# Three-tile adjacency chunks, a stacked remainder tile and written-out blocks in a graph layer with expert routing

### What is the reference?

```python
x = x + relu(adj @ (item_feat @ W_item.T + b_item) + layernorm(x) @ W_user.T + b_user)
z = layernorm(x)                      # 10000 x 128, adj is 10000 x 10000, float32
probs = softmax(z @ gate_w + gate_b)  # 8 experts
idx, prb = argmax(probs), max(probs)  # each token goes to one expert, position pos in its list
kept = pos < 1563                     # capacity of an expert
x = x + nan_to_num((relu(z @ w1[idx] + b1[idx]) @ w2[idx] + b2[idx]) * prb * kept)
```

### What does the change do?

- A chunk is three item tiles (128 x 1500), so there are 26 chunks and a remainder for each block instead of 39 and a remainder. The input is laid out so that a chunk's row is 6000 bytes, in one block of memory.
- The rings: six raw buffers of three tiles (was ten of two), four of `a_hi` and three of `a_lo` (was five each). Buffers are counted over the whole stream, by `order` and `freed`.
- The remainder's 16 rows are loaded three times, at partitions 0, 32 and 64: `a_rest` holds high, low, high, and `h_hi` holds high, high, low. One product stands for three.
- The 20 blocks are written out, so every wait is on a constant. The other work of a block stands at new chunk numbers: for instance the count product is after chunk 22 on TensorE and `place` after chunk 23 on VectorE (before: 30 and 32 of chunks two thirds as long).
- In block 0 the item features come in three buffers of three tiles, and the fills of the slot table are issued every third chunk.

```diff
-CT = 2
+CT = 3
 FULL = KT // CT
 CHUNKS = FULL + 1
-PER_ROW = 26
-RAW = 10
-SPLIT = 5
+RAW = 6
+HI = 4
+LO = 3
+STACK = 32
+RS = 3 * STACK
+ITM = 3
...
         h_hi = sb("h_hi", [P, (KT + 1) * D], f32r)
-        h_lo = sb("h_lo", [P, (KT + 1) * D], f32r)
+        h_lo = sb("h_lo", [P, KT * D], f32r)
         raw = [sb(f"raw{i}", [P, CT * U]) for i in range(RAW)]
-        raw_rest = sb("raw_rest", [P, U])
-        a_hi = [sb(f"a_hi{i}", [P, CT * U], f32r) for i in range(SPLIT)]
-        a_lo = [sb(f"a_lo{i}", [P, CT * U], f32r) for i in range(SPLIT)]
-        itm = [sb(f"itm{i}", [P, CT * P]) for i in range(4)]
+        raw_rest = sb("raw_rest", [RS, U])
+        a_hi = [sb(f"a_hi{i}", [P, CT * U], f32r) for i in range(HI)]
+        a_lo = [sb(f"a_lo{i}", [P, CT * U], f32r) for i in range(LO)]
+        a_rest = sb("a_rest", [RS, U], f32r)
+        itm = [sb(f"itm{i}", [P, CT * P]) for i in range(ITM)]
...
         def blocks(e, body):
 
 
-            body(0, 0)
-            body(1, 1)
-            with e.Fori(1, NB // 2) as i:
-                body(i * 2, 0)
-                body(i * 2 + 1, 1)
-
-        def tiles(c):
-            return CT if c < FULL else 1
-
-        def source(c):
-
-            return raw[c % RAW][:] if c < FULL else raw_rest[:]
+            for u in range(NB):
+                body(u, u % 2)
+
+        def order(u, c):
+
+            return u * FULL + c
+
+        def freed(u, c, ring):
+
+            v, b = divmod(order(u, c) - ring, FULL)
+            return v * CHUNKS + b + 1
 
         block = ctx.enter_context(nc.Block())
...
-                    if not (first and c < RAW):
-                        sp.wait_ge(lo_ready, u * CHUNKS + (c - RAW + 1))
-                    row, at = c * CT // PER_ROW, c * CT % PER_ROW
-                    sp.dma_start(raw[c % RAW][:], adj_main[u, row, :, at * U:(at + CT) * U]).then_inc(raw_full[c % RAW], 16)
-                    if c == 10:
+                    if order(u, c) >= RAW:
+                        sp.wait_ge(lo_ready, freed(u, c, RAW))
+                    sp.dma_start(raw[order(u, c) % RAW][:], adj_main[u, c]).then_inc(raw_full[order(u, c) % RAW], 16)
+                    if c == 7:
                         if first:
                             sp.wait_ge(zeroed, 1)
                         else:
                             sp.wait_ge(lo_ready, u * CHUNKS)
-                        sp.dma_start(raw_rest[0:REST, :], adj_rest[u, :, :]).then_inc(rest_full, 16)
...
+                        for i in range(3):
+                            sp.dma_start(raw_rest[i * STACK:i * STACK + REST, :], adj_rest[u, :, :]).then_inc(rest_full, 16)
...
             def split_high(u, c):
-                if c < FULL:
-                    loads = (FULL - c % RAW - 1) // RAW + 1
-                    act.wait_ge(raw_full[c % RAW], (u * loads + (c // RAW + 1)) * 16)
-                else:
-                    act.wait_ge(rest_full, (u + 1) * 16)
-                if not (type(u) is int and u == 0 and c < SPLIT):
-                    act.wait_ge(chunk_done, u * CHUNKS + (c - SPLIT + 1))
-                nc.scalar.activation(a_hi[c % SPLIT][:, 0:tiles(c) * U], source(c), ACT.Copy).then_inc(hi_ready, 1)
+                n = order(u, c)
+                act.wait_ge(raw_full[n % RAW], (n // RAW + 1) * 16)
+                if n >= HI:
+                    act.wait_ge(chunk_done, freed(u, c, HI))
+                nc.scalar.activation(a_hi[n % HI][:], raw[n % RAW][:], ACT.Copy).then_inc(hi_ready, 1)
+
+            def round_rest(u):
+                act.wait_ge(rest_full, (u + 1) * 48)
+                if not (type(u) is int and u == 0):
+                    act.wait_ge(chunk_done, u * CHUNKS)
+                nc.scalar.activation(a_rest[:], raw_rest[:], ACT.Copy).then_inc(hi_ready, 1)
...
-                for c in range(CHUNKS):
+                for c in range(FULL):
                     split_high(u, c)
-                    if first and c + 1 < CHUNKS:
+                    if first:
                         h_high(c + 1)
                     if c == 3 and not first:
                         relu(u - 1, 1 - par)
-                    if c == 13:
+                    if c == 10:
                         std_1(u)
                         if not first:
                             std_2(u - 1)
-                    if c == 23:
+                    if c == 18:
                         copy_xn1t(u)
-                    if c == 20 and not first:
+                    if c == 16 and not first:
                         copy_xn2t(u - 1)
-                    if c == 26 and not first:
+                    if c == 19 and not first:
                         exp_(u - 1)
+                round_rest(u)
 
             act.wait_ge(consts_in, 32)
             act.wait_ge(set_up, 1)
...
+                if c < FULL:
+                    n, at = CT * D, c * CT * D
+                    nc.vector.tensor_tensor(h_lo[:, at:at + n], ps_h[c % 2][:, 0:n], h_hi[:, at:at + n].bitcast(f32),
+                                            ALU.subtract).then_inc(hlo_ready, 1)
+                else:
+                    low = h_hi[2 * STACK:RS, KT * D:]
+                    nc.vector.tensor_tensor(low, ps_h[c % 2][2 * STACK:RS, 0:D], low.bitcast(f32),
+                                            ALU.subtract).then_inc(hlo_ready, 1)
 
             def split_low(u, c):
                 dve.wait_ge(hi_ready, u * CHUNKS + (c + 1))
-                n = tiles(c) * U
-                nc.vector.tensor_tensor(a_lo[c % SPLIT][:, 0:n], source(c), a_hi[c % SPLIT][:, 0:n].bitcast(f32),
+                n = order(u, c)
+                if n >= LO:
+                    dve.wait_ge(chunk_done, freed(u, c, LO))
+                nc.vector.tensor_tensor(a_lo[n % LO][:], raw[n % RAW][:], a_hi[n % HI][:].bitcast(f32),
                                         ALU.subtract).then_inc(lo_ready, 1)
+
+            def lower_rest(u):
+
+                dve.wait_ge(hi_ready, (u + 1) * CHUNKS)
+                low = a_rest[STACK:2 * STACK, :]
+                nc.vector.tensor_tensor(low, raw_rest[STACK:2 * STACK, :], low.bitcast(f32), ALU.subtract).then_inc(lo_ready, 1)
 
             def stats_1(u, par):
...
-                for c in range(CHUNKS):
+                for c in range(FULL):
                     split_low(u, c)
-                    if first and c + 1 < CHUNKS:
+                    if first:
                         h_low(c + 1)
-                    if c == 2:
+                    if c == 1:
                         stats_1(u, par)
-                    if c == 17:
+                    if c == 13:
                         norm_1(u, par)
                     if not first:
+                        if c == 7:
+                            add_x1(u - 1, 1 - par)
                         if c == 8:
-                            add_x1(u - 1, 1 - par)
-                        if c == 10:
                             stats_2(u - 1)
-                        if c == 15:
+                        if c == 11:
                             norm_2(u - 1)
+                        if c == 18:
+                            gate_shift(u - 1)
+                        if c == 20:
+                            softmax(u - 1)
+                        if c == 21:
+                            choose(u - 1)
+                            count_rows(u - 1)
+                        if c == 23:
+                            place(u - 1)
                         if c == 24:
-                            gate_shift(u - 1)
-                        if c == 27:
-                            softmax(u - 1)
-                        if c == 28:
-                            choose(u - 1)
-                        if c == 29:
-                            count_rows(u - 1)
-                        if c == 32:
-                            place(u - 1)
-                        if c == 33:
                             address(u - 1)
-                        if c == 34:
+                        if c == 25:
...
-                for k in range(tiles(c)):
+                for k in range(CT):
                     t = c * CT + k
-                    hi, lo = a_hi[c % SPLIT][:, k * U:(k + 1) * U], a_lo[c % SPLIT][:, k * U:(k + 1) * U]
+                    hi, lo = a_hi[order(u, c) % HI][:, k * U:(k + 1) * U], a_lo[order(u, c) % LO][:, k * U:(k + 1) * U]
                     wh, wl = h_hi[:, t * D:(t + 1) * D], h_lo[:, t * D:(t + 1) * D]
                     nc.tensor.matmul(acc[par][:], wh, hi, start=(t == 0), stop=False)
                     nc.tensor.matmul(acc[par][:], wh, lo, start=False, stop=False)
-                    last = nc.tensor.matmul(acc[par][:], wl, hi, start=False, stop=(t == KT))
+                    last = nc.tensor.matmul(acc[par][:], wl, hi, start=False, stop=False)
                 last.then_inc(chunk_done, 1)
+
+            def rest_product(u, par):
+
+                if type(u) is int and u == 0:
+                    pe.wait_ge(hlo_ready, CHUNKS)
```

(113 more changed lines are left out.)

### What did one profiled run look like?

How to read it: one execution, slowest core, us unless ns; L and a number is a source line. 1 busy time by engine, 2 the same in 40 slices (tenths; PEclk the granted TensorE clock), 3 DMA queues, 4 the chain that set the end, 5 groups by cost and what they waited for, 6 DMA issues and landing times. The chain is left out here.

```text
span 1476.9 us, 24369 instructions
## 1 busy us (share of the span) xinstructions
PE 1371.0 (93%) x6452; PEld 1132.4 (77%) x6452; DVE 1241.5 (84%) x2195; ACT 1058.1 (72%) x1353; POOL 275.2 (19%) x196
## 2 busy tenths in 40 slices
PE   6889999999999999999999999999999992899972
PEld 4668888888888888888788888888878882798861
DVE  5659999999999999999898999999899983688761
ACT  3547777787787777777777777777778771998840
POOL 0000201101001011011010110110110102188885
PEclk9999999999999999999999999999999996899995
DMA  9999999999999899999999999989999981555430
GB/s 285 291 310 392 328 387 348 341 387 337 334 395 336 334 396 328 359 371 324 356 327 368 354 342 385 350 325 408 322 351 395 324 322 30 151 156 161 136 111 15
DMA packets 162413, 453.08 MB, mean 307 GB/s; under 512 B 22148, under 2 KB 54943, under 8 KB 162341
## 3 DMA queue, kind: packets, MB, share of 16 engines
q1 hardware_dynamic: 152356, 444.33, 83.8%
q0 software_dynamic: 9984, 8.04, 1.9%
HBM read 428.15 MB, written 27.82 MB: 309 GB/s over the span
## 5 line engine op out<-in xcount | busy, mean ns | idle before, releaser
L246 ACT ACTIVATE a_hi<-raw 128x1000 fp32r<-128x1000 f32 x780 | 795.4, 1040 | 200.4 <-PE acc L551 171.3
L356 DVE TENSOR_TENSOR a_lo<-raw,a_hi 128x1000 fp32r<-128x1000 f32 x780 | 892.9, 1194 | 35.5 <-ACT a_hi L246 26.2
L549 PE MATMUL acc<-a_hi,h_hi 128*128 128x500 f32 x1580 | 639.7, 405 | 9.2 <-DVE a_lo L356 8.9
L550 PE MATMUL acc<-a_lo,h_hi 128*128 128x500 f32 x1580 | 615.7, 390 | 0.0
L551 PE MATMUL acc<-a_hi,h_lo 128*128 128x500 f32 x1580 | 615.5, 390 | 0.0
L549 PEld LDWEIGHTS acc<-a_hi,h_hi 128*128 128x128 f32 x1580 | 298.7, 189 | 81.9 <-DVE a_lo L356 23.3
L551 PEld LDWEIGHTS acc<-a_hi,h_lo 128*128 128x128 f32 x1580 | 298.2, 189 | 62.8
L550 PEld LDWEIGHTS acc<-a_lo,h_hi 128*128 128x128 f32 x1580 | 298.9, 189 | 57.5 <-issue 4.4
L624 POOL DMA_INDIRECT slots<-pay,slot_i x80 | 128.3, 1603 | 1121.8 <-DVE slot_i L470 921.0
L1008 POOL DMA_INDIRECT out<-res,natr x112 | 146.7, 1310 | 67.4 <-DVE res L896 40.9
L796 ACT ACTIVATE hr<-ps,wgt 128x336 f32<-128x336 f32 (+1 forms) x128 | 67.3, 599 | 5.0 <-PE ps L960 4.6
(11 more groups left out here) (113 smaller groups left out, 912.8 us busy)
## 6 DMA issues: line engine op xcount, KB each, us to landing
raw<-adj_main SPq DMA_DIRECT2D x780, 500.0 KB, 6.6
slots<-fill SPq DMA_DIRECT2D x8, 808.5 KB, 13.4
natr<-slots SPq DMA_DIRECT2D x8, 808.5 KB, 5.7
natx<-slots SPq DMA_DIRECT2D x7, 808.5 KB, 7.1
xin<-x_in SPq DMA_DIRECT2D x20, 250.0 KB
itm<-item_t SPq DMA_DIRECT2D x39, 128.0 KB, 8.2
y_all<-yt SPq DMA_DIRECT2D x16, 224.0 KB
out<-pay SPq DMA_DIRECT2D x12, 250.0 KB
```

The costliest lines, as they stand in the source:

```text
L246: nc.scalar.activation(a_hi[c % SPLIT][:, 0:tiles(c) * U], source(c), ACT.Copy).then_inc(hi_ready, 1)
L356: nc.vector.tensor_tensor(a_lo[c % SPLIT][:, 0:n], source(c), a_hi[c % SPLIT][:, 0:n].bitcast(f32), ALU.subtract).then_inc(lo_ready, 1)
L549: nc.tensor.matmul(acc[par][:], wh, hi, start=(t == 0), stop=False)
L550: nc.tensor.matmul(acc[par][:], wh, lo, start=False, stop=False)
```

### How fast was the old version?

| | |
|---|---|
| median of 3 runs | 1479.24 us (1478.13 to 1484.13) |
| the profiled execution, its span | 1478.92 us, 1476.9 us |
| mean granted TensorE clock | 0.969 |
| busy in the span: PE, PEld, DVE, ACT, POOL | 93%, 77%, 84%, 72%, 19% |
| PE busy, 100 to 1150 us | over 98% |
| PE busy, 0 to 50 and 50 to 100 us | 36.55 and 41.25 us, DMA at 286 and 293 GB/s |
| stream ends, experts begin | about 1225 us |
| one block of the stream, from one count product to the next (570.51 to 628.25) | 57.74 us |
| from one product to the next in a run (16 weight loads, 628.16 to 631.80) | 0.2275 us |
| ACT waiting for PE to free `a_hi`, 200 to 1100 us | 146.6 us |

### What was predicted before the run?

TensorE and VectorE were taken to bound the adjacency stream together. Holds (+1.7 us) less products (0.45) gave about +1.2 us a block, +23 over 19 blocks, with some 5 perhaps given back in block 0: 1494 us, range 1466 to 1508.

### Faster or slower?

Slower: a run takes 2.6% more time than it did.

The changed kernel takes 1518.15 us (median, 1514.71 to 1521.19) against 1480.38 us. The ratio to the kernel before is 1.0256, 95% interval 1.0227 to 1.0284: slower by 2.6%, 38 us.

What follows compares the result with a forecast made beforehand.

Steps and rivals of the forecast that it cites:

- The main cause: TensorE after the count product: with one chunk of three tiles in hand, holds of 2.3 us a block against 0.6.
- the sum: Per block: +1.7 us of holds and -0.45 of products, about +1.2 us, or +23 us over 19 blocks.
- The stacked remainder: Remainder of each block on TensorE: stacking removes two products, -0.45 us a block.
- The room for VectorE: VectorE's subtractions: chunks of 1500 columns at about 1.63 us each, so it gains 1.2 us of room a block.
- The step that failed: DMA of the adjacency stream: no cost was summed; only block 0's longer rows might give back some 5 us.
- The gain forecast for block 0: Block 0, bound by DMA: longer rows may give back some 5 us, an estimate no row prices.
- The late scatter: Scatter of rows to the experts' slots: an odd late one, some 5 us, may come or go.
- The strongest opposite case: VectorE's saved overhead keeps TensorE as well supplied as before: 0.45 + 0.6 us removed, 1459 us; faster overall given 0.23.
- Writing out the blocks: The loop over the twenty blocks: it costs nothing visible, so no term was summed for it.

### Why was the prediction right in its direction and too small?

- **The main cause was in the sum.** The prediction held that, with VectorE's placing only one chunk of three tiles ahead of the count product that it waits for, TensorE would wait 0.8, 0.3, 0.8 and 0.4 us at four places of a block, 2.3 in all. The trace has 0.75, 0.20, 0.97 and 0.41, again 2.3. The main cause of the slower kernel is this order of work, in which VectorE waits for the count product while TensorE has only one chunk of work in hand: with placing and addressing each moved one chunk later the changed kernel took 1483.3 us where it takes 1518.2, and with placing, addressing and slots one chunk earlier the old kernel took 1502.2 where it takes 1479. The first has 1.6 us less a block before the stores of x1 to the output begin, the second 1.4 us more.
- **The stacked remainder gave what was counted.** Two products fewer are 0.45 us of a block; the net of holds and products was put at +1.2 us a block and was +1.36 over the first eight periods (57.71 to 59.07), 24.5 us over the 18 block periods of the run.
- **The room for VectorE was a little smaller than counted, and bought nothing at the count.** The prediction gave VectorE 1.2 us of room a block from fewer and longer subtractions. Its own figures (26 chunks at 1.63 us for 39 at 1.11) give 0.9, and in the traces all its subtractions of chunks took 876.0 us for 892.9, 0.85 us a block less. VectorE waits longer for the count, 2.63 us for 1.91, because of the order: in the old kernel with placing, addressing and slots one chunk earlier, and no work saved, the wait was 3.01 us, and in the changed kernel with placing and addressing later it was 0.59. By the Trainium skill, "VectorE: DVE Perf Modes", section "The TRN2 errata", operations from SBUF pay a fixed cost per instruction, and a float32 `tensor_tensor` add of N columns takes (N+151)/0.96 ns. For 1000 and 1500 columns that is 1199 and 1720 ns, and the trace agrees for this subtraction, with 1194 and 1715.
- **The step that failed: DMA was left out of the sum, but for a gain.** The prediction summed only products and holds, and put at nothing, without a reason, what the smaller ring of raw buffers might cost (18 tiles in place of 20, in grains of three). After the stores of x1 to the output begin, the raw chunks came late and the last ten periods took 26.3 us more than before, where the holds account for 13.6: some 13 us not in the sum. A seventh raw buffer took off 13 us (1505.4 us) and brought ScalarE's waits for raw from 71.5 to 6.1 us over the run; leaving the stores out shortened the last ten periods by 14.4 us, and the kernel by 9, to 1508.9, as its trace has a second late scatter. This term alone carried the time out of the range, whose top was 1508.
- **The gain forecast for block 0 wasn't there.** Longer rows were to give back some 5 us, by an estimate that no row priced. The first relu, which follows the end of block 0, started at 123.1 us, 121.7 before, and the first count product came 3.4 us later. That is some 8 us of the miss of 24. Another 3 lie in the forecast itself: its sum comes to 1479 + 23 - 5 = 1497 us, and it said 1494.
- **The late scatter did not come or go.** The prediction left some 5 us open for one. All eight traces, of eight kernels, have it, at the same scatter, the 40th of 80, which GpSimd began 5.4 to 7.8 us after the one before it. It made the block 5.3 us longer than the undisturbed ones in the kernel before and 7.6 in the changed one.
- **A longer wait near the end cost nothing that shows.** The last x1 sum waited 7.56 us for the scatter of the block before, 4.22 before the change. The period around it (the 19th) took 25.40 us, 25.52 before.
- **The strongest opposite case** was that VectorE's saving would keep TensorE as well supplied as before, for 1459 us. It failed on the order of work: VectorE was free and stood waiting for TensorE's count. With placing and addressing one chunk later an undisturbed block did fall below the old kernel's, 57.50 us for 57.71, but late raw chunks, a first count 3.4 us later and a costlier late scatter brought the whole to 1483.3. On the matmuls' busy time the holds hardly show: it is 97% over 100 to 1150 us, against 99% before, while the weight loads' busy share there fell from 81% to 78%. The Trainium skill, "Perfetto Trace Analysis", section "Identifying the Most-Contended Engine", says that matmul busy time is a poor measure of how close a kernel is to roofline, because matmuls are pipelined, and that the busy share of the weight loads is a good one. The trace agrees so far: at 97% the matmuls look full where the weight loads leave room.
- **Writing out the blocks cost nothing.** The old kernel with its blocks written out took 1477.75 us, ratio 0.9996 (0.9984 to 1.0008).

### What carries over to other kernels?

When chunks grow, count again what a consumer has in hand, in microseconds, at each point where its producer waits for it. Here one chunk of lead at one product was worth 23 us in the old kernel and 35 in the changed one. Moving side work by a chunk is a cheap test of such a point. And a ring's look-ahead that covers the steady stream may not cover a store or scatter that starts halfway: look at waits by period, not in total.

### What did the runs show of the hardware?

- The look-ahead that DMA needs is a sharp edge here: in the changed kernel, with 15, 18 and 21 tiles of 250 KB, ScalarE waited 279.0, 71.5 and 6.1 us for raw, at a median of 6.6 to 7.2 us from issue to landing in all three.
- Ten stores of 250 KB fall into the last ten block periods, under 1% of the bytes that the kernel moves (455 MB). Without them these periods took 14.4 us less.
- GpSimd's 40th scatter of 80 began late in all eight traces, after 5.4 to 7.8 us in which it waited for nothing that the profile shows; its other gaps in that block are 0.30 us. It is the same scatter with loops or written-out blocks on the other engines, with five, six or seven raw buffers, and without the x1 stores, and it began at anything from 703 to 737 us. What sets it stays open. The block with it was 2.9 us longer than the undisturbed ones with five raw buffers and 5.3 to 7.6 in the other kernels.
